# Retention state: the outer product formed per quadrant with 32 value columns, and a broadcast read

## What was changed

Each quadrant's matmul of the outer product multiplies its 32 key columns with the 32 value columns of that quadrant's two heads alone, where it had all 128 value columns of the group. The result takes 64 columns of PSUM in place of 256. The first VectorE operation of `update_state` reads those 32 columns four times, with a stride of zero, and multiplies them with the same mask into the same 128x256 state as before. The number of matmuls and weight loads, the mask and the later operations stay.

```diff
                 def update_state(batch, k):
 
                     dve.wait_ge(st_done, UPDATES * batch + k + 1)
-                    part = m_ps[:, D:2 * D].rearrange("p (g n) -> p g n", g=KD)
+                    part = m_ps[:, D:D + KD * QUAD].rearrange("p (g n) -> p g n", g=KD).unsqueeze(2).broadcast_to([P, KD, NQ, QUAD])
+                    own = own_head[:, :, :].rearrange("p g (r n) -> p g r n", r=NQ)
                     if k == 0:
-                        dve.tensor_tensor(state[:, 0, :, :], part, own_head[:, :, :], ALU.mult).then_inc(state_done, 1)
+                        dve.tensor_tensor(state[:, 0, :, :].rearrange("p g (r n) -> p g r n", r=NQ), part, own,
+                                          ALU.mult).then_inc(state_done, 1)
                         return
-                    dve.tensor_tensor(fresh[:, :, :], part, own_head[:, :, :], ALU.mult).then_inc(fresh_done, 1)
+                    dve.tensor_tensor(fresh[:, :, :].rearrange("p g (r n) -> p g r n", r=NQ), part, own,
+                                      ALU.mult).then_inc(fresh_done, 1)
...
                             quad, w = slice(r * QUAD, (r + 1) * QUAD), slice(g * P + r * QUAD, g * P + (r + 1) * QUAD)
-                            last = pe.matmul(m_ps[quad, D + g * P:D + (g + 1) * P], ks[:, w],
-                                             v_wide[:, c, g * NQ:(g + 1) * NQ, 0::PH, :], start=True, stop=True)
+                            last = pe.matmul(m_ps[quad, D + g * QUAD:D + (g + 1) * QUAD], ks[:, w],
+                                             v_wide[:, c, g * NQ + r, 0::PH, :], start=True, stop=True)
                     last.then_inc(st_done, 1)
```

## What the kernel has to compute

```python
p = ln_x @ proj_w[i] + proj_b[i]
q, k, v, xo = jnp.split(p, 4, axis=-1)          # then (B, 16 heads, L, 16)
scores = jnp.einsum('bhld,bhmd->bhlm', q, k) * D[None]   # D: gamma_h ** (l - m), causal
ret = jnp.einsum('bhlm,bhmd->bhld', scores, v)
...
ret = (ret * silu(xo)) @ reto_w[i] + reto_b[i]
x = x + ret
...                                              # then a feed-forward network
```

## Where the time went without the edit

| what | value |
| --- | --- |
| median of three runs | 1401.37 us |
| span of the profiled execution | 1398.0 us |
| TensorE busy, share of the span | 1316.6 us, 94% |
| VectorE busy, share of the span | 1009.6 us, 72% |
| TensorE busy in the stretch 400 to 700 us (retention) | 297.72 of 300 us, granted clock 1.00 |
| VectorE busy in the same stretch | 226.16 of 300 us |
| outer products, TensorE busy, matmul records | 34.92 us, 896 |

### One profiled run, no edit

How to read it: one execution, slowest core, us unless ns; L and a number is a source line. 1 busy time by engine, 2 the same in 40 slices (tenths; PEclk the granted TensorE clock), 3 DMA queues, 4 the chain that set the end, 5 groups by cost and what they waited for, 6 DMA issues and landing times.

```text
span 1398.0 us, 30727 instructions
## 1 busy us (share of the span) xinstructions
PE 1316.6 (94%) x11824; PEld 1086.2 (78%) x11824; DVE 1009.6 (72%) x2391; ACT 615.2 (44%) x1034; POOL 575.0 (41%) x460
## 2 busy tenths in 40 slices
PE   5879988998999999999998999999999999999997
PEld 2459988566878878878887888888788776799964
DVE  5756466699778777776786777887887887755745
ACT  4636655422443433433433523423433756666631
POOL 0636270743233233232433434354355347272635
PEclk9989999999999999999999999999999999999999
DMA  9988797821000000000001000000000039487844
GB/s 318 383 265 253 222 346 264 278 70 31 2 2 2 1 2 1 2 1 7 30 13 61 2 1 16 2 16 11 7 16 17 17 101 372 152 277 220 264 141 152
DMA packets 113867, 151.63 MB, mean 108 GB/s; under 512 B 12224, under 2 KB 96192, under 8 KB 113728
## 3 DMA queue, kind: packets, MB, share of 16 engines
q1 hardware_dynamic: 99328, 114.02, 24.7%
q0 software_dynamic: 12288, 33.57, 7.2%
q10 hardware_dynamic: 2112, 2.10, 0.5%
HBM read 78.21 MB, written 71.43 MB: 107 GB/s over the span
## 4 chain that ended last, share of the span: by engine, by line
PE 63%; DVE 15%; issue 1%; ACT 1%; SPq 1%; DMA 0%; POOL 0%; DVEq 0%; ACTq 0%
PE l_w_ps L83 9%; PE l_w_ps L85 8%; PE l_w_ps L84 8%; DVE l_probs L2223 5%; PE l_banks L2507 4%; PE l_rm_ps L2539 3%; PE l_banks L83 2%; PE l_banks L84 2%; PE l_banks L85 2%; PE l_rm_ps L2532 2%; PE b_gu_ps L83 2%; PE b_gu_ps L84 2%; PE b_gu_ps L85 2%; DVE l_f_lo L2254 2%; PE b_t_ps L415 1%; DVE l_full L2176 1%
## 5 line engine op out<-in xcount | busy, mean ns | idle before, releaser
L2223 DVE TENSOR_TENSOR l_probs<-l_banks,l_past 128x512 f32<-128x512 f32 x256 | 160.2, 685 | 29.8 <-PE l_banks L2507 29.7
L1964 ACT ACTIVATE l_act_f<-l_w_ps,l_ffn_b 128x512 f32<-128x512 f32 x120 | 82.6, 688 | 164.8 <-PE l_w_ps L85 159.9
L83 PE MATMUL l_w_ps<-l_w_hi,l_f_hi 128*128 128x256 f32 x496 | 143.6, 290 | 2.6 <-DVE l_f_lo L2254 2.4
L84 PE MATMUL l_w_ps<-l_w_lo,l_f_hi 128*128 128x256 f32 x496 | 139.6, 281 | 0.0
L85 PE MATMUL l_w_ps<-l_w_hi,l_f_lo 128*128 128x256 f32 x496 | 139.6, 281 | 0.0
L2059 POOL TENSOR_TENSOR l_g_lo<-l_q,l_g_hi 128x1024 fp32r<-128x1024 f32 x16 | 39.2, 2447 | 158.1 <-ACT l_g_hi L1955 158.1
L83 PE MATMUL l_w_ps<-l_b_hi,l_w_hi 128*128 128x512 f32 x240 | 102.4, 427 | 0.3 <-ACT l_f_hi L1965 0.3
L2046 POOL TENSOR_TENSOR l_q_wide<-l_q,l_pair_mask 128x1024 f32<-128x1024 f32 x32 | 60.0, 1896 | 100.7 <-DVE l_q L2191 100.0
L83 PEld LDWEIGHTS l_w_ps<-l_w_hi,l_f_hi 128*128 128x128 f32 x496 | 93.4, 188 | 8.8 <-issue 8.7
L804 POOL DMA_INDIRECT rows<-a_xn,a_pos_i x64 | 65.6, 1025 | 82.6 <-DVE a_pos_i L969 63.8
L2254 DVE TENSOR_TENSOR l_f_lo<-l_act_f,l_f_hi 128x512 fp32r<-128x512 f32 x128 | 85.4, 703 | 13.8 <-ACT l_f_hi L1965 13.8
(11 more groups left out here) (432 smaller groups left out, 4052.1 us busy)
## 6 DMA issues: line engine op xcount, KB each, us to landing
rows<-a_zeros SPq DMA_DIRECT2D x14, 1024.0 KB, 12.4
a_xb<-rows SPq DMA_DIRECT2D x46, 256.0 KB, 4.2
rows<-a_yb SPq DMA_DIRECT2D x46, 256.0 KB
b_xb<-rows SPq DMA_DIRECT2D x46, 256.0 KB, 3.4
rows<-b_yb SPq DMA_DIRECT2D x46, 256.0 KB, 3.6
a_w_in<-in_moe_w SPq DMA_DIRECT2D x15, 384.0 KB, 10.0
low_dram<-a_w_lo SPq DMA_DIRECT2D x15, 384.0 KB, 6.4
b_w_lo<-low_dram SPq DMA_DIRECT2D x15, 384.0 KB, 8.8
```

The lines of the kernel that those rows point to most:

```text
L83: tensor.matmul(out, w_hi, x_hi, start=start, stop=False)
L84: tensor.matmul(out, w_hi, x_lo, start=False, stop=False)
L1964: nc.scalar.activation(act_f[:, f, :], hidden_ps(b, f), ACT.Gelu, bias=ffn1_b[:, b.layer, f:f + 1]).then_inc(act_done, 1)
L2223: dve.tensor_tensor(probs[c % 2][:, r * w:(r + 1) * w].rearrange("p (h n) -> p h n", n=P), banks[:, r, :].rearrange("p (h n) -> p h n", n= ...
```

## Measured

Run time went down by 0.76%.

The changed kernel takes 1389.47 us (median of four runs, 1387.46 to 1390.93) against 1401.21 us before on the same chip: a ratio of 0.9924, 95% interval 0.9908 to 0.9940, or 11.7 us. The profiled execution's span is 1385.7 us.

A forecast was written before the change was run, and what follows sets the result against it. The prediction took TensorE to bound the retention: 56 outer products, each saving 0.22 us, would take 12.3 us off the kernel's time, giving 1389 us, with a range of 1383 to 1399 us.

The forecast's parts named there:

- TensorE bounds the retention, so that an outer product's saving passes on almost one for one: Retention: TensorE, busy 297.72 of 300 us, carries the chain unbroken, so outer-product savings shorten the time almost one for one.
- The size of one saving, 0.22 us: Outer product: its 0.44 us on the chain falls by 0.22 us, its 16 weight loads then taking 0.16 to 0.27 us.
- 10 to 17 ns for a load of 32 columns: Outer product's weight loads: estimated from the scores' 128-column loads, 67 ns apart; 0.16 to 0.27 us for all 16.
- How many savings count, all 56: All outer products: each of the 56 saves 0.22 us, 12.3 us together.
- its end hardly moves and costs nothing: six-plus feed-forward matmuls hide it: VectorE's first update operation: starts only after four maskings of 2.48 us, so its end costs TensorE no time.
- VectorE's first operation of the update stays near 0.41 us with the broadcast read: VectorE's state update: the first operation still writes 128x256 elements, so it should keep about 0.41 us.
- The gap of 0.43 us ahead of the next full-width matmul stays: TensorE behind the outer product: the 0.43 us gap before the next full-width matmul is unchanged.
- The ways to no gain or to a slower kernel: Outer-product waves: 110 ns loads space them, no change (within 0.2%: 0.15); or exposed loads add 6 us, 1407 us (slower: 0.06).
- the 12.3 foretold: Whole kernel: total saving in us, from 56 outer products at 0.22 us each.

## Afterwards

### Why the prediction came true in its sum, and where two steps of it missed

The kernel works a tile of 512 tokens in four chunks of 128. Behind a chunk TensorE forms an outer product of keys and values in 16 passes (four waves of one pass in each of the four quadrants, each pass with its own load of weights), and VectorE makes the state from it, after four maskings of the next chunk's scores.

The main cause is that TensorE, which bounds the retention in the chunks after a tile's first, streams 32 columns in place of 128 in each pass of the outer product: one holds the chain that ended last for 0.12 us where it held it for 0.44, and 40 of the 56, those outside the first chunks, make the gain. At about 0.30 us each they come to 12.0 us, where 11.7 were measured (1401.21 to 1389.47 us); two of the 40, in the opening tile, bring nothing by the trace, which leaves 11.4. With the matmuls left wide and only VectorE's broadcast read changed, the ratio to the kernel before was 1.0002.

- **TensorE bounds the retention, so that an outer product's saving passes on almost one for one:** held in the chunks after a tile's first (0.30 us of the 0.32 saved), not in the first, where VectorE's state ends the wait (below). The busy share does not tell the two apart. Before the change TensorE was busy 297.72 of 300 us between 400 and 700 us, afterwards still 295.96 (length, then busy time of TensorE's matmuls, its loads, VectorE, ScalarE and GpSimd, the granted clock):

```profile
400.00:700.00 300.00, 295.96 (x3221) 252.33 (x3212) 229.51 (x541) 114.85 (x168) 95.81 (x54) 1.00 0.02 6
```

- **The size of one saving, 0.22 us:** missed, it is 0.30 to 0.31. The step that failed is "10 to 17 ns for a load of 32 columns", worked out from the scores' passes, which are 67 ns apart with loads of 128 columns; measured, the 16 passes with their loads took 0.12 us of the chain, 7 to 8 ns each, where the step gave 0.16 to 0.27. The scores' spacing is only a ceiling for a load. The trace of before had the figure itself: TensorE's records of the outer product's line in stretches of 10 ns (matmuls under way, then loads under way):

```profile
727.77:727.78 0.01, 0.01 (x4) 0.01 (x4) 1.00 0.00 0
727.78:727.79 0.01, 0.01 (x5) 0.01 (x5) 1.00 0.00 0
727.79:727.80 0.01, 0.01 (x7) 0.01 (x6) 1.00 0.00 0
727.80:727.81 0.01, 0.01 (x8) 0.01 (x5) 1.00 0.00 0
727.81:727.82 0.01, 0.01 (x8) 0.01 (x4) 1.00 0.00 0
```

  Four new matmuls, each behind its own load, began within 30 ns (6 to 7 ns apart), and the next wave came 109 ns after the start of this one: feeding was fast, and streaming set the wave. After the change the waves are 28 to 32 ns apart. Halving the columns again, to 16, left the starts where they were and the time at a ratio of 0.9924, so at 32 columns a floor is reached.

- **How many savings count, all 56:** missed, about 40 do. The prediction read one chunk, the second of a tile, where the chain runs through TensorE without a break, and carried it to all. In the first chunk only six feed-forward matmuls, 1.4 us, stand behind the outer product, where the second has twelve and the third eighteen; VectorE makes the state after its four maskings, later than those six end, and the keys' transposes that follow wait for it, 0.30 us before the change and 0.61 after in one such tile. The step that failed is "its end hardly moves and costs nothing: six-plus feed-forward matmuls hide it": VectorE's end did not move (4.87 us after the start of that chunk's scores before the change, 4.86 after), but six matmuls do not hide it, and where that end is what TensorE waits for, a faster TensorE gains nothing. With the first chunks' matmuls wide again the ratio was 0.9911 (the change whole: 0.9924), with all the others wide 1.0003. With the state in the first chunks updated after two of the four maskings the kernel ran about 5 us faster still (0.9888; 3.4 us in the stretches that the edit touches, by the trace). The same early state with the first chunks' matmuls wide gave 0.9913, no gain over 0.9911: there the narrow matmuls and the early state pay only together. In half of the tiles GpSimd's low part of the feed-forward input was the next thing to wait for, in the other half the banks that the later maskings free.

- **VectorE's first operation of the update stays near 0.41 us with the broadcast read:** held, 416 ns (median) against 417.

- **The gap of 0.43 us ahead of the next full-width matmul stays:** held, 0.43 us in the chain before and after.

- **The ways to no gain or to a slower kernel** had the 110 ns of a load's record as what spaces the waves, or as exposed. Neither is so: in the changed kernel the waves are 28 to 32 ns apart and up to twelve loads are under way at once, in these stretches of 20 ns (matmuls under way, then loads):

```profile
716.78:716.80 0.02, 0.02 (x10) 0.02 (x9) 1.00 0.00 0
716.80:716.82 0.02, 0.02 (x12) 0.02 (x12) 1.00 0.00 0
```

The two misses, 0.30 for 0.22 us and 40 for 56, nearly cancel: 12.0 us against the 12.3 foretold. The direction and the main cause were foreseen; that the sum came so close was luck.

On the floor of the passes, the Trainium skill, "TensorEngine Tiling (Array Packing)", section Performance Considerations, states a cost of about 60 cycles for every matmul on trn2, so that one with a single column takes as long as one with 60. At the granted clock of 1.00, 2.4 GHz, that would be 25 ns, an estimate from that page; the runs show waves of 28 to 32 ns for 16 as for 32 columns, which agrees with such a cost in each quadrant and not across them, since four quadrants' matmuls start within 20 ns. That this cost is the cause is not shown: four starts 7 ns apart already fill 28 ns, and the loads were the same in both kernels.

### What to carry to other kernels

Before a saving on the bounding engine is multiplied by its count, look at every kind of place where it occurs (first, middle, last piece of a tile) for what ends the wait behind it: a place where another engine's result ends it gives nothing, however busy the bounding engine is overall (here 99%). For narrow matmuls in four quadrants, read the distance of starts within a wave and between waves, not the length of a record; what streams less than the floor between waves saves no more. Where an edit's sum comes out right, test its terms all the same: here the count was 40 rather than 56, and the other 16 paid, 3 to 5 us, only once the wait that hid them was moved too; moving that wait with their matmuls wide paid nothing.

### What the runs showed of the hardware that was not expected

A matmul's record shrinks by the same amount per column over the three widths measured (273 ns for 128 columns, 196 for 32, 183 for 16: 0.80 and 0.81 ns a column), but from 32 to 16 columns the distance between passes does not follow. Loads of 32 columns, each some 110 ns long in the records, start 6 to 7 ns apart in different quadrants and overlap twelve deep. The Trainium skill, "TensorEngine Tiling (Array Packing)", section Tiling Modes, says that different tiles can run their loads and matmuls in parallel; the trace agrees for the four quadrants. Twelve loads in four quadrants are three to a quadrant, so a load's record is no measure of how long it keeps its quadrant from the next.
